# Expansion passes of a linear attention: order of ScalarE's work where one pass ends and the next begins

**Profiler page.** How to read it: one execution, slowest core, us unless ns; L and a number is a source line. 1 busy time by engine, 2 the same in 40 slices (tenths; PEclk the granted TensorE clock), 3 DMA queues, 4 the chain that set the end, 5 groups by cost and what they waited for, 6 DMA issues and landing times.

```text
span 982.5 us, 20935 instructions
## 1 busy us (share of the span) xinstructions
PE 798.1 (81%) x5642; PEld 482.3 (49%) x5643; DVE 701.9 (71%) x1572; ACT 464.5 (47%) x884; POOL 408.6 (42%) x466
## 2 busy tenths in 40 slices
PE   6899773537988886868788747999899999999995
PEld 5765220113555552111177634666566666666663
DVE  4569748574445556868657678989878888888884
ACT  2334355435422327686843533555444554445542
POOL 5059888888311247786000204730022222333322
PEclk9999795757999997978889657999999999999998
DMA  6444444444110013344400692230322222222221
GB/s 205 146 144 140 124 133 128 132 137 142 32 57 1 2 32 116 121 131 124 192 1 1 254 350 102 69 86 12 122 37 32 32 32 32 32 32 32 32 29 17
DMA packets 65532, 87.84 MB, mean 89 GB/s; under 512 B 13600, under 2 KB 51824, under 8 KB 64336
## 3 DMA queue, kind: packets, MB, share of 16 engines
q1 hardware_dynamic: 54816, 69.96, 22.9%
q0 software_dynamic: 9504, 14.73, 7.2%
q10 hardware_dynamic: 1168, 2.58, 0.9%
HBM read 53.74 MB, written 33.51 MB: 89 GB/s over the span
## 4 chain that ended last, share of the span: by engine, by line
PE 57%; DVE 19%; ACT 10%; issue 8%; DMA 4%; DVEq 1%; POOL 0%; ACTq 0%; SPq 0%; POOLq 0%
PE psum L1135 20%; PE psum L1154 9%; PE psum L1144 4%; DMA arena<-in_patches 3%; PE psum L860 2%; PE psum L446 2%; ACT arena_b L1257 2%; DVE arena_b L489 2%; PE psum L457 2%; DVE arena L1568 2%; PE psum L1079 2%; PE psum L1023 2%; PE psum L340 2%; DVE arena L1573 2%; PE psum L887 2%
## 5 line engine op out<-in xcount | busy, mean ns | idle before, releaser
L1135 PE MATMUL psum<-arena,xT 128*128 (+1 forms) x930 | 235.6, 385 | 11.8 <-issue 6.9
L845 POOL DMA_INDIRECT out<-orow,dest x44 | 79.3, 1803 | 189.4 <-DVE orow L1789 177.8
L1385 ACT ACTIVATE arena_b<-psum 128x256 f32<-128x256 f32 x186 | 71.3, 384 | 183.5 <-PE psum L1135 167.7
L1775 DVE SCALAR_TENSOR_TENSOR arena_b<-arena_b 128x256 f16<-128x256 f32 x372 | 141.1, 421 | 14.2
L1154 PE MATMUL psum<-arena,hidT 128*128 (+1 forms) x1116 | 127.5, 247 | 1.0 <-ACT hidT L1390 1.0
L1135 PEld LDWEIGHTS psum<-arena,xT 128*128 128x128 f16 x930 | 87.0, 99 | 83.8 <-issue 18.0
L1390 ACT ACTIVATE hidT<-psum 128x512 f16<-128x512 f16 x186 | 110.8, 596 | 8.8 <-PE psum L1144 8.1
L772 POOL TENSOR_TENSOR hidT<-stage,scale 128x512 f16<-128x512 f32 (+1 forms) x81 | 79.2, 978 | 73.4 <-DMA stage<-in_w 70.1
L1768 DVE TENSOR_SCALAR arena_b<-psum 128x256 f32<-128x256 f32 x186 | 78.8, 424 | 30.2 <-ACT arena_b L1385 27.5
L887 PE MATMUL psum<-arena 97*128 (+3 forms) x288 | 96.8, 496 | 2.5 <-DVE arena_b L408 1.4
L1154 PEld LDWEIGHTS psum<-arena,hidT 128*128 128x128 f16 x1116 | 89.9, 98 | 6.5 <-issue 1.6
(11 more groups left out here) (229 smaller groups left out, 1219.2 us busy)
## 6 DMA issues: line engine op xcount, KB each, us to landing
stage<-in_w SPq DMA_DIRECT2D x54, 256.0 KB, 2.9
arena<-parts SPq DMA_DIRECT2D x8, 1536.0 KB, 13.6
arena<-in_patches SPq DMA_DIRECT2D x18, 384.0 KB, 3.1
parts<-hidT SPq DMA_DIRECT2D x54, 128.0 KB, 2.4
parts<-stage SPq DMA_DIRECT2D x54, 128.0 KB, 2.5
stage<-in_w SPq DMA_DIRECT2D x27, 192.0 KB, 2.5
arena<-parts SPq DMA_DIRECT2D x8, 576.0 KB, 35.2
xrow<-slots SPq DMA_DIRECT2D x44, 96.0 KB, 1.9
```

Of the source, the lines that this page charges most:

```text
L845: pool.indirect_dma_start(out[:, :], bass.IndirectOffsetOnAxis(dest[:, m, 0:1], 0), orow[:, m % 2, :], None, compute_op=ALU.add).then_inc( ...
L1135: mm = pe.matmul(bank[u][:, :], xT16[:, b, k, :], w13_all[:, ds(e * 2 * W13 + w * W13 + h * 2 * HIDDEN + u * 512, 512)], start=(k, h, w) = ...
L1775: dve.scalar_tensor_tensor(out=dst, in0=sgate[:, u, :], scalar=SILU_LIMIT, in1=sup[:, u, :], op0=ALU.min, op1=ALU.mult).then_inc(hid_parts, 1)
```

**Old kernel.**

- time, median of 3 runs: 986.57 us
- the profiled execution's own time: 984.28 us
- its span: 982.5 us
- TensorE busy: 798.1 us, 81%
- VectorE busy: 701.9 us, 71%
- ScalarE busy: 464.5 us, 47%
- first pass, 381.0 to 438.2 us: TensorE 41.34, VectorE 44.17, ScalarE 42.67 us busy; granted clock 0.86
- second pass, 438.2 to 494.0 us: TensorE 42.75, VectorE 42.11, ScalarE 42.68 us busy; granted clock 0.84
- third pass, 494.0 to 543.4 us: TensorE 42.57, VectorE 33.30, ScalarE 17.43 us busy; granted clock 0.95

**Reference program.**

```python
def _ln(x, g, b):
    mu = jnp.mean(x, axis=-1, keepdims=True)
    var = jnp.mean(jnp.square(x - mu), axis=-1, keepdims=True)
    return (x - mu) * jax.lax.rsqrt(var + LN_EPS) * g + b

def _mlp(x, W, b, g, be):
    return jax.nn.gelu(_ln(x @ W + b, g, be), approximate=False)
...
out = out / (q_k_sum + 1e-06)
for i in reversed(range(STAGES)):
    out = _mlp(out, exp_W[i], exp_b[i], exp_g[i], exp_be[i])
out = out.transpose(0, 2, 1, 3).reshape(b, n, H * D)
return out @ Wo + bo
```

**Modification.** ScalarE's order at the end of a pass was: Gelu of the last couple, table load, square of couple 16, variances of chunk 4, logarithm and exponential of chunks 0 to 3, square of couple 17, variances of chunk 5, logarithm and exponential of chunks 4 and 5, table load, first Gelu of the next pass. After the change both squares come ahead of the table load, and the logarithm and the exponential of chunks 4 and 5 move into the next pass, ahead of the Gelu of couple 7 (in the third pass ahead of that of couple 6), with a table load of their own on either side. The same is done with chunks 4 and 5 of the first pass's deviations.

```diff
             core_var_copy(GROUPS - 2)
             core_var_copy(GROUPS - 1)
-            r_part(act, STAGES + 1, HEAD, CHUNKS, core_var, GROUPS)
+            LATE_PART = 2 * COUPLES
+
+            def late_part(i):
+                act.preload_act_table_set(LN_EXP_TABLES)
+                if i:
+                    r_part(act, STAGES + 2 * i + 1, HEAD, CHUNKS, es[i].var_out, CHUNKS)
+                else:
+                    r_part(act, STAGES + 1, HEAD, CHUNKS, core_var, GROUPS)
+                act.preload_act_table(ACT.Gelu)
+
             for i in range(STAGES):
                 G = es[i]
                 s = 2 * STAGES - 1 - i
                 act.preload_act_table(ACT.Gelu)
                 if i < STAGES - 1:
                     Fn = es[i + 1]
-                    n = STAGES + 2 * (i + 1)
                     g2_act(act, G, s, 0)
-                    for q in range(ALL - 2):
+                    for q in range(ALL - 1):
+                        if q == LATE_PART:
+                            late_part(i)
                         g2_act(act, G, s, q + 1)
                         sq2_act(act, Fn, s - 1, q)
                         if q >= COUPLES and q % COUPLES == 1:
                             var2_act(act, Fn, q // COUPLES - 1)
-                    g2_act(act, G, s, ALL - 1)
+                    sq2_act(act, Fn, s - 1, ALL - 1)
                     act.preload_act_table_set(LN_EXP_TABLES)
-                    sq2_act(act, Fn, s - 1, ALL - 2)
-                    var2_act(act, Fn, CHUNKS - 2)
-                    r_part(act, n, 0, HEAD, Fn.var_out, HEAD)
-                    sq2_act(act, Fn, s - 1, ALL - 1)
+                    r_part(act, STAGES + 2 * (i + 1), 0, HEAD, Fn.var_out, HEAD)
                     var2_act(act, Fn, CHUNKS - 1)
-                    r_part(act, n + 1, HEAD, CHUNKS, Fn.var_out, CHUNKS)
                 else:
                     for q in range(ALL):
+                        if q == LATE_PART:
+                            late_part(i)
                         g2_act(act, G, s, q, consumed=True)
```

**Estimate beforehand.** VectorE was taken as nearest to full in the passes, with everything hanging on ScalarE at a seam. 986.6 less 2.9 at the seams plus 7.3 in the passes gave 991.0, shaded to 990.5 us, between 987.0 and 993.0.

**After the run.** The edit cost 0.76% of the run time.

The changed kernel takes 993.62 us (median of 20 runs) where the one before, run beside it, takes 986.46: a ratio of 1.0076, 95% interval 1.0056 to 1.0096, slower by about 7.2 us. The forecast was slower, at 990.5 us with a range of 987.0 to 993.0; the time lies above the range.

The account below looks back on a forecast made before the run.

Parts of the forecast that it names:

- the right sign: Whole kernel: the change makes it slower, chance 0.80, against 0.13 for the same and 0.07 for faster.
- The seams win 2.9 us: Where passes begin or meet: 0.8 us won at the first seam, 1.5 at the second, 0.6 at the first pass's start.
- The first reason: First seam: with the square earlier, VectorE's copy ends early and the split starts when the first exponential ends, winning 0.8 us.
- The second: Second seam: the first Gelu is no longer held up by the second logarithm, exponential and table load, winning 1.5 us.
- The block is 4.4 us and cannot be absorbed: In every pass: two table loads of 1.28 and two activations of 0.94 us; VectorE has no gaps to win losses back.
- The rival: In the passes: ScalarE's gaps of 1.5 to 2.5 us per chunk absorb the block, giving 984.0 us; faster had chance 0.07.
- The block costs 7.3 us in the three passes: In the passes: later ScalarE work loses some 2.4 us in the first, 3.0 in the second, 1.9 in the third.
- VectorE comes nearest to being full: In the passes: of three engines handing couples on in turn, VectorE is nearest full, without gaps to win back 2.4 us.
- VectorE's residual work would overlap part, leaving 1.9 us in the third pass: Third pass: output product starts three us later; VectorE's residual work, which made TensorE wait, overlaps part, and 1.9 us remain.
- the forecast's sum: Whole kernel: 986.6 less 2.9 won at the seams plus 7.3 lost in the passes, 991.0 us, shaded to 990.5.

**Why the forecast had the right sign and too small a size.**

The kernel became 7.2 us slower (ratio 1.0076) because the logarithm and exponential of chunks 4 and 5, with a table load on either side, now stand as one block of 4.5 us in ScalarE's order in the middle of each of the three passes, where the other engines wait for ScalarE's next Gelu. With that move alone the kernel took 994.47 us beside 985.55; with the squares at the seams (where one pass ends and the next begins) earlier and nothing moved into the passes it took 983.04 beside the same 985.55.

- **The seams win 2.9 us: right in size, and at the second seam in part by luck.** The forecast gave 0.8 us to the first seam, because VectorE's copy of the last couple would no longer stand between the exponential and the split; 1.5 to the second, because the second logarithm, exponential and table load would no longer hold up the first Gelu; and 0.6 to the start of the first pass. The trace has 0.9, 1.8 and 0.55, 3.3 together, and the earlier square alone made the kernel 2.5 us faster. The first reason holds: in every kernel with the square earlier the split starts 7.53 us after the last Gelu, in those without it 8.44. The second does not: with the square alone, which leaves the second logarithm and exponential at the seam, the Gelu of couple 1 of the third pass comes 12.39 us after the last Gelu of the second, just as in the whole change, against 13.76 before; with the block moved and the square left, it comes at 13.29. Most of the seams' gain belongs to the square; the 0.55 us at the start of the first pass belong to the moved part.
- **The block is 4.4 us and cannot be absorbed: right.** It measured 4.51 us (398.49 to 403.00 in the first pass). The rival, that ScalarE's gaps of 1.5 to 2.5 us would take it up for a time of 984.0 us, fell: the gaps lie on one engine while it waits for the others, which in turn wait for it.
- **The block costs 7.3 us in the three passes: the step that failed.** The sum took the arrival of ScalarE's work behind the block (2.4, 3.0 and 1.9 us late; the forecast's own figures for the first, 404.0 and 401.44, give 2.6) and then let TensorE work on at its old durations. The stretches around the block grew by 3.9, 4.7 and 3.1 us, 11.7 together, in the profiled execution, and by 11.6 in a second profile of the same kernel. The term put at nothing is TensorE's clock. TensorE waited 4.26 us in the first two passes and 3.01 in the third, and then ran in part at the lower of its two levels, 1.2 instead of 2.4 GHz: the mean granted clock was 0.61, 0.52 and 0.66 behind the blocks, where it had been 1.00 at the same couples. The product and the sum behind the block took 1.56 and 1.49 us instead of 0.88 and 0.84, which is 1.33 us, and the output product 3.88 instead of 2.11, which is 1.77 us. Where products that nothing reads filled part of the wait and the clock stayed at 1.00, 0.80 and 1.00, the stretches grew by 2.5, 3.5 and 1.4 us, 7.4 together: the sum of the arrivals was right, and the clock was what it lacked.
- **VectorE comes nearest to being full: not so in all passes.** The forecast took it that VectorE has no gaps in which to win the loss back, and asked nothing of TensorE. In the second and third pass TensorE was the busier of the two before the change (42.75 against 42.11 us and 42.57 against 33.30), so there was little room to hide slower products there.
- **VectorE's residual work would overlap part, leaving 1.9 us in the third pass: right as far as it went.** The product behind the block started 3.2 us late, three in the forecast, and with the clock kept at 1.00 the stretch grew by 1.4 us only. It grew by 3.1 in the changed kernel, where that product took 1.77 us longer.

The size of the missed term was measured. With products that nothing reads in TensorE's wait, the whole change took 989.85 us beside 993.37 without them on the same chip, 3.5 us less by the medians and 2.8 by the ratios to the kernel before (1.0048 and 1.0076); an earlier pair, each against its own runs of the kernel before, gave 3.0 and 3.4. The mean granted clock over whole executions was 0.902 and 0.903 in the two sets without them and 0.906 and 0.9065 in the two with them. So some 3 of the 7.2 us hang on the clock. The filled kernel is 3.9 and 4.1 us above the one before, and the forecast's sum was 4.4 above it. In the kernel before, seven such products at the same couple of the first two passes, where the clock was at 1.00 already, changed nothing (ratio 1.0001), so they do not help by themselves. The Trainium skill, "TensorE: Matmul & The Clock Gate", section "HAM oscillation — how this bites in real kernels", describes waits between bursts of products after which TensorE starts at half its clock; the rows behind the three blocks agree, with the product of 0.88 us at 1.56.

On the table loads the Trainium skill, "ScalarE: Activation LUTs", section "What ACT_TABLE_LOAD costs", gives about 1283 ns for the load, which the rows have as 1.28 us, and a drain of about 1380 ns for each switch besides. The trace has no such drain here: the load starts 0.02 us after the square ends and the next activation 0.01 us after the load, so the measurement decides, and 1.28 us is the price of one switch in this block.

Left open is where in the passes the clock takes its share. The clock also falls at other couples, in the kernel before too (its second pass had 0.84 on the mean, with 1.00 at couple 7), and at different moments in each execution: the stretch from couple 9 to the end of the first pass was 23.4 us in one profile of the changed kernel and 20.4 in another. The filled kernel kept the clock behind all three blocks for the most part in one profile (4.3 of the 6.3 us between the pair's passes lie in the block stretches), and in the other only in the third pass (1.7 of 4.8). So the 3 us are what the idle products gave back in all; the clock's full share may be larger, and its part right behind the blocks is not measured apart.

**What to carry to other kernels.**

When work is moved from a seam, where it may already run beside other engines' work, into the middle of a loop whose engines hand tiles to each other, price it by how late the next engine is served, not by the moving engine's share of busy time. Add what TensorE does after the wait: here a wait of 3 to 4.3 us was followed by 1.3 to 1.8 us of slower products. Look first at whether the work at the seam is hidden; here the small half of the change (one square earlier) brought most of the seams' gain, and a table switch on either side made the moved half more than twice as long as its two activations.

**What was not expected of the hardware.**

Fourteen idle products of 2.44 us inside a wait of more than four, with 1.99 us of idleness left behind them, kept the next products at 0.88 us in one execution and not in another (1.47 us), though the rows of TensorE just ahead of them had the same lengths. The order of the instructions alone did not settle the clock in this kernel. The kernel before itself ranged from 981.3 to 991.9 us over 20 runs, which is why a 7 us change needs many runs to be sized.
